# A ring of two output buffers in place of three in a pipelined attention loop

## The edit

The ring `y_buf` has two buffers of 128x256 f32 in place of three, and so two semaphores count its stores. A write of block n+2 now reuses the buffer of block n, and waits for the store of block n; before it was block n+3 that did so.

```diff
-R_Y = 3
...
-            y_buf = ring("y_buf", R_Y, [P, TB], F32)
+            y_buf = ring("y_buf", 2, [P, TB], F32)
...
-            stored = [sem(f"stored{i}") for i in range(R_Y)]
+            stored = [sem("stored0"), sem("stored1")]
...
-                        sp.dma_start(y_dram[k.n], y_buf[k.i % R_Y][:]).then_inc(stored[k.i % R_Y], 16)
+                        sp.dma_start(y_dram[k.n], y_buf[k.i % 2][:]).then_inc(stored[k.i % 2], 16)
...
-                    for i in range(R_Y):
-                        sp.wait_ge(stored[i], 16 * len(range(i, NIT, R_Y)))
+                        sp.wait_ge(stored[i], 16 * (NIT // 2))
...
-                        at_least(dve, stored[k.i % R_Y], 16 * k.turn(R_Y))
-                        v.scalar_tensor_tensor(y_buf[k.i % R_Y][:], ROWS[:, 0:TB], neg_rms[:, 0:1], gate[k.i % R_GATE][:],
+                        at_least(dve, stored[k.i % 2], 16 * (k.turn(2)))
+                        v.scalar_tensor_tensor(y_buf[k.i % 2][:], ROWS[:, 0:TB], neg_rms[:, 0:1], gate[k.i % R_GATE][:],
                                                ALU.mult, ALU.mult).then_inc(rows_kept.sem, 1)
```

## The program it belongs to

```python
            S = S * jnp.exp(gt)[..., None, None]
            for i in range(nh):
                kS = jnp.einsum('bhd,bhde->bhe', ki, S)
                S = S + bi[..., None, None] * (ki[..., None] * (vi - kS)[:, :, None, :])
            o = jnp.einsum('bhd,bhde->bhe', qt, S)
...
        o = o * jax.lax.rsqrt(jnp.mean(o * o, -1, keepdims=True) + 1e-05) * rms_weight
        o = o * jax.nn.silu(gate)
        return o.reshape(b, t, h * dv) @ Wo
```

## Where the time went without the edit

| | |
|---|---|
| time, median of 3 | 4348.03 us (4343.35 to 4351.44) |
| time of the profiled execution | 4348.03 us, span 4346.2 us |
| TensorE busy | 3955.6 us (91%) |
| VectorE busy | 3490.1 us (80%) |
| ScalarE busy | 3347.6 us (77%) |
| GpSimd busy | 2394.4 us (55%) |
| writes of `y_buf` (L1212) | 128, 476 ns each, first start at 214.4 us, last at 3444.5 us |
| stores of `y_buf` (L614) | 128, first issued at 255.4 us, last at 3445.0 us, landed after 1.7 / 10.1 / 12.8 us (least, median, most) |

### Profiler output for the unedited kernel

One profiled execution on the slowest core, in us unless ns is written; L12 is line 12 of the kernel. 1 busy time (PEld: TensorE's weight loads), 2 busy tenths in 40 slices (PEclk: granted clock), 3 DMA queues, 4 the chain that ended last, 5 costly groups with the idle time before them and its releaser, 6 DMA issues. The chain is left out here.

```text
span 4346.2 us, 131625 instructions
## 1 busy us (share of the span) xinstructions
PE 3955.6 (91%) x47876; PEld 3637.7 (84%) x47876; DVE 3490.1 (80%) x9822; ACT 3347.6 (77%) x9032; POOL 2394.4 (55%) x2511
## 2 busy tenths in 40 slices
PE   1999999999999999999999999999999785999990
PEld 0799999999999889999999999999999674888880
DVE  6899999999999999999999999999999433444445
ACT  3788888888888888888888888888888411655551
POOL 3566666666666666667666766676666222000005
PEclk6899999999999999999999999999999786999995
DMA  6222333333333343233323322333333243666664
GB/s 253 67 83 87 92 86 87 87 84 93 87 87 75 87 102 85 74 91 101 84 74 88 102 83 78 88 101 80 83 87 93 85 151 127 217 236 236 226 216 121
DMA packets 307824, 485.08 MB, mean 112 GB/s; under 512 B 38784, under 2 KB 252800, under 8 KB 288384
## 3 DMA queue, kind: packets, MB, share of 16 engines
q1 hardware_dynamic: 290448, 449.65, 35.2%
q0 software_dynamic: 6144, 16.79, 1.2%
q10 hardware_dynamic: 10608, 10.23, 0.7%
HBM read 352.02 MB, written 107.75 MB: 106 GB/s over the span
## 5 line engine op out<-in xcount | busy, mean ns | idle before, releaser
L1113 DVE SCALAR_TENSOR_TENSOR conv_acc<-bank,conv_sb,conv_acc 128x256 f32<-128x256 f32 x2304 | 1089.8, 478 | 14.1 <-ACT conv_acc L924 4.7
L673 PE MATMUL bank<-x_cur,w_cur 128*128 128x259 f16 (+1 forms) x6144 | 854.4, 275 | 28.0 <-DVE v_rows L1101 24.9
L1172 DVE CAST_PREDICATED xs_lev<-mask_sb,bank 128x256 f16<-128x256 uint16 x1536 | 664.4, 433 | 102.5 <-PE bank L737 76.5
L673 PEld LDWEIGHTS bank<-x_cur,w_cur 128*128 128x128 f16 (+1 forms) x6144 | 564.5, 98 | 92.4 <-DVE v_rows L1101 25.8
L984 ACT ACTIVATE inv<-bank 128x256 f16<-128x256 f32 x1536 | 606.3, 395 | 36.4 <-PE bank L749 8.7
L1295 POOL TENSOR_TENSOR decay<-decay_tok,cst 128x512 f32<-128x512 f32 x256 | 320.1, 1273 | 488.8 <-ACT decay_tok L958 488.8
L993 ACT ACTIVATE invt<-bank 128x256 f16<-128x256 f32 x1280 | 509.0, 398 | 90.3 <-PE bank L761 72.7
L792 PE MATMUL bank<-state,kq_t 128*128 128x128 f32 x2048 | 446.8, 300 | 2.0 <-DVE state L1195 2.0
L737 PE MATMUL bank<-inv,n_high 128*128 128x64 f16 x6144 | 431.4, 192 | 3.6 <-issue 1.2
L800 PE MATMUL bank<-rhs,inv_t 128*128 128x128 f32 x2048 | 427.5, 301 | 3.1 <-DVE rhs L1188 3.1
L807 PE MATMUL bank<-w_sol,k_rows 128*128 128x128 f32 x2048 | 422.3, 298 | 2.1 <-ACT w_sol L1003 1.9
(11 more groups left out here) (245 smaller groups left out, 11500.6 us busy)
## 6 DMA issues: line engine op xcount, KB each, us to landing
w_cur<-w_parts_scratch SPq DMA_DIRECT2D x128, 1024.0 KB, 10.4
ew<-e_parts_scratch SPq DMA_DIRECT2D x117, 896.0 KB, 6.3
x_cur<-x_parts_scratch SPq DMA_DIRECT2D x128, 259.0 KB, 7.2
x_slots<-no_rows SPq DMA_DIRECT2D x128, 256.0 KB, 10.4
e_parts_scratch<-e_pair SPq DMA_DIRECT2D x96, 224.0 KB, 7.4
o_rows<-w_sol SPq DMA_DIRECT2D x512, 32.0 KB, 4.1
y_scratch<-y_buf SPq DMA_DIRECT2D x128, 128.0 KB, 10.1
y_in<-y_scratch SPq DMA_DIRECT2D x32, 512.0 KB, 4.1
```

The source lines that it names most:

```text
L673: last = mm(bank[i % 2][:, 0:PW], w_cur[k.i % 2][:, wp, kt, c * P:(c + 1) * P].bitcast(BF16 if wp else F16), x_cur[k.i % 2][:, xp, kt, 0:P ...
L1113: v.scalar_tensor_tensor(acc, bank[at % 2][:, i:i + TB], conv_sb[:, k.h, c, i:i + 1], acc, ALU.mult, ALU.add).then_inc(tap_step.sem if i < ...
L1172: v.copy_predicated(half(xs_lev[g][l - 1][:], l, 0), half(mask4(l), l, 0).bitcast(U16), packed(halves(LEVX), l)).then_inc(x_kept.sem, 1)
```

## Expected

TensorE was taken to set the attention loop's pace, 2920 of 3000 us busy. From 4348 us, 126 blocks x 0.37 us of wait reaching TensorE = 47 us gave 4395 us, range 4348 to 4475.

## Measured

The edit cost 0.77% of the run time.

The kernel with two buffers took 4379.70 us (median of 4 executions, 4376.87 to 4382.69) where the kernel before took 4345.69 us (4343.05 to 4351.44): ratio 1.0077, 95% interval 1.0059 to 1.0094. That is 34.0 us more.

What follows compares the result with a forecast made beforehand.

Steps and rivals of the forecast that it cites:

- The cause: Attention loop: the write of y_buf for block n+2 must find block n's store landed, with about 10 us to land.
- The size of the wait: Write of y_buf in the attention loop: a wait of 0 to 2.3 us per block, on average some 0.7 us.
- The share that is absorbed: VectorE's 2.0 us idle per block and 0.7 us before the key transposes absorb part; 0.37 us per block reaches TensorE.
- That a slip is not regained by an earlier store: SyncE's store hangs behind the next inputs' load, which waits for TensorE's projections, so slips are not regained; no separate size.
- The way to no slowdown: Attention loop: most waits under 0.7 us of slack, long ones made up from VectorE's idle; 4348 us, within 0.2% chance 0.18.

## Afterwards

### Why the prediction was right, and which terms were off

The prediction was slower, 4395 us in a range of 4348 to 4475; the kernel took 4379.7 us.

**The cause was right.** The forecast was that the write of `y_buf` for block n+2 must now find the store of block n landed, and that it had only about the 10 us which that store takes. The main cause of the 34 us is this wait. In the trace after the change 47 writes waited 43.7 us in all for a store, and the loop's last write came 37.0 us later. With two buffers kept and the store (with the store of zeros ahead of it) issued 22 us earlier the waits were none and the kernel took 4344.8 us; with three buffers placed and only two used it took 4380.3 us. So neither the size of the ring nor the place of the buffers costs anything, only the landing of the store does. And it goes by the dose: with two buffers and the store of zeros issued behind that of `y_buf`, which then landed 0.7 us earlier, the waits were 15.2 us and the kernel took 4357.1 us.

**The size of the wait was put too high.** The forecast took 0.7 us per block, 126 x 0.7 = 88 us, from two blocks, one without a wait and one with 2.3 us. The second one came from the worst stretch. Read in full, the trace before would have given the sum: the landing of the store of block n set against the start of the write of block n+2 is late in 63 of 126 blocks, by 48.8 us together. The trace after has 43.7 us. The waits are uneven: 24.2 us of them fall between 1200 and 1700 us, where stores took 11.6 us to land already before the change, and none between 2580 and 3050 us, where they took 8.6 us.

**The share that is absorbed was put too high.** The forecast let 0.37 of 0.7 us, about half, reach TensorE, since VectorE had 2.0 us idle per block and TensorE's key transposes came 0.7 us behind the write. In fact 37.0 of 43.7 us, 85%, reached the end of the loop. By block, with how much longer the time from write to write was than for the same block in the kernel before (the last column adds up to 37.6 us, as the first write came 0.5 us earlier after the change):

```text
wait of the block    blocks   waited us   longer us
under 0.5 us           19        6.5         4.9
0.5 to 1 us             9        7.1         5.8
1 us and over          19       30.1        30.3
no wait                          0.0        -3.4
```

Waits under 0.5 us lose a quarter, and the blocks without a wait give 3.4 us back. Long waits are paid nearly whole. (One stop of TensorE of 1.4 us ahead of a projection, at the same instruction in every one of these kernels, fell between two other writes after the change; without it the second and third row end in 7.1 and 28.9 us.) Two things that the trace shows bear on it. The gap behind the write was 0.7 us in the one block read, but 0.55 us in the median, and it closes only down to 0.15 us, so it takes up 0.4 us. And VectorE's idle time, 285.2 us between first and last write, shrank by 4.5 us beside the new waits. The likely reason for that, argued and not tried apart: between 300 and 3300 us before the change 138.5 of VectorE's 239 us idle are waits for TensorE's results (65.6 us ahead of the gram products and 64.2 us ahead of the masks are the largest), so when TensorE stands too there is nothing to catch up with. Half the forecast's wait and 1.6 times its share (0.85 for 0.53) made 37 us of the loop instead of 47: two misses in opposite ways, and that the middle of the forecast lies near the time owes something to that. With one of them alone the sum would have been 88 x 0.85 = 75 us or 43.7 x 0.53 = 23 us, both still inside the range.

**That a slip is not regained by an earlier store was right.** The load of the next inputs waits for TensorE's last projection, and the store stands behind the load: its median landing is 12.04 us behind that load both before the change and after it. A block stretched by 2 us therefore gives its store no more room, and 17 writes in a row, from 1299 to 1736 us, each waited 0.8 to 2.4 us, while their blocks lasted up to 29.0 us, where the median block lasted 25.6 us before.

**The way to no slowdown did not come.** By it, most waits would lie under the 0.7 us of slack and VectorE's idle time would make up the rest. 22 of the 47 were under it, but the 19 of 1 us and over hold 30.1 of 43.7 us and were not made up.

### What to carry to other kernels

How many buffers a ring needs is a question about landing times against the write that comes round next, and the trace before answers it: for every use set the landing of the transfer against the start of the write that would wait for it, and sum what is late, since a median (here 10.1 us against about 10 us of room) hides both the sum and where it sits. Where the transfer lands late because other transfers are issued ahead of it, look for the moment at which its data were ready: here they were ready 40.6 us before the issue (median), and moving one line, which brought the issue 22 us forward, made the third buffer needless. A wait on an engine that is idle 8% of its time is not free if that idle time is itself waiting for the pace-setting engine.

### What the runs showed of the hardware

- From landing to the write that waits for it takes about 0.12 us: so far behind the landing did the waiting writes after the change start.
- A stop of TensorE of 2 us was followed by 3.4 us at the lower clock. Granted clock (the third figure from the end) in the stretches around the 2.40 us wait after the change:

```profile
1378.00:1379.00 1.00, 1.00 (x18) 0.89 (x16) 0.00 (x0) 1.00 (x4) 1.00 (x2) 1.00 0.33 99
1379.00:1381.00 2.00, 0.06 (x3) 0.01 (x1) 0.61 (x2) 0.48 (x2) 0.50 (x1) 1.00 0.04 9
1381.00:1382.00 1.00, 0.95 (x13) 0.74 (x13) 1.00 (x4) 0.00 (x0) 0.00 (x0) 1.00 0.00 0
1382.30:1385.70 3.40, 3.40 (x29) 3.00 (x28) 2.36 (x6) 2.34 (x10) 0.00 (x0) 0.50 0.00 0
1386.00:1388.00 2.00, 2.00 (x36) 1.87 (x36) 1.78 (x7) 1.58 (x6) 0.82 (x1) 1.00 0.05 12
```

  TensorE is busy 0.06 of 2 us, works 1.3 us at full clock and then has the lower of its levels (0.50, 1.2 of 2.4 GHz) for 3.4 us. It does 29 matmuls in these 3.4 us, and 36 in 2 us behind them. The loop after the change has three such stretches between 140 and 3400 us, from 1382.3, 1464.2 and 1600.8 us, each within 2 us of the start of a write that had waited 2.3 to 2.4 us. The waits of 2.35 us before 1518.8 and of 2.11 us before 1629.0 brought none, and the kernel before has none between 140 and 3400 us. Together the three are 10.2 us at half clock and so cost at most some 5 us, an estimate, of the 37 us. At 1464.2 and 1600.8 the stop of 1.36 and 1.23 us just ahead is not the store's alone: the same two instructions come after a stop of 1.37 and 1.23 us in the kernel before, with no fall of the clock. The Trainium skill (TensorE: Matmul & The Clock Gate, Part 1: The HAM clock gate) says that the clock is gated by how busy TensorE has been recently; the trace agrees with that.
- The time that SyncE needs to issue a transfer goes with its place in a burst, not with the transfer. Issues in one body of the kernel with the zeros behind the store (start, us):

```profile
1463.76 0.57 SPq L596 DMA_DIRECT2D x_cur<-x_parts_scratch  x1
1464.37 0.62 SPq L599 DMA_DIRECT2D w_cur<-w_parts_scratch  x1
1465.04 0.43 SPq L612 DMA_DIRECT2D y_scratch<-y_buf  x1
1465.51 3.15 SPq L613 DMA_DIRECT2D x_slots<-no_rows  x1
```

  The fourth issue takes 3.15 us, and here it is the store of zeros; in the changed kernel, where the store of `y_buf` is mostly fourth, that one takes 3.14 us (median), and in the body at 2054 us of the two-buffer kernel with the store in front the fourth is the store of an expert piece, with 3.36 us. With 0.43 us to issue the store of `y_buf` landed after 10.0 us (median), with 3.14 us after 10.1 us: the longer issue did not delay its landing.
- What stands ahead in the queue sets the landing. One body of the kernel before, issued from 2027.20 us, and then the body shown above with the zeros behind the store (size, us from issue to landing):

```profile
w_cur<-w_parts_scratch SPq DMA_DIRECT2D x1, 1024.0 KB, 10.3
x_slots<-no_rows SPq DMA_DIRECT2D x1, 256.0 KB, 10.3
y_scratch<-y_buf SPq DMA_DIRECT2D x1, 128.0 KB, 10.0
...
w_cur<-w_parts_scratch SPq DMA_DIRECT2D x1, 1024.0 KB, 11.2
x_slots<-no_rows SPq DMA_DIRECT2D x1, 256.0 KB, 11.1
y_scratch<-y_buf SPq DMA_DIRECT2D x1, 128.0 KB, 10.9
```

  Over all bodies of the kernel before the zeros (256 KB) land 0.61 us behind the weights and the store (128 KB) 0.33 us behind the zeros (medians); with the two exchanged the store lands 0.35 us behind the weights and the zeros 0.63 us behind the store. So what 256 KB ahead cost is 0.6 us, about what the zeros take. The Trainium skill (DMA: Bandwidth & Descriptors, Queues, rings and completion order) says that each DMA engine takes the descriptors of a ring in order, but that a later one may finish its write first; here weights, zeros and store landed in the order of their issue in every body, both ways round.
- Between 1200 and 1700 us stores land later because what is ahead of them does: in the kernel before the inputs land 9.6 us behind their issue there in place of 7.2 (medians), the weights 12.1 in place of 11.2 and the store 13.5 in place of 12.1, against 1700 to 2580 us. Why the inputs land later there stays open.
